# Two-layer AdaLN transformer: order of the input normalisation in the set-up stage

**Profile.** The page is one execution under the profiler, slowest core; times in us unless marked ns, Lnnn a source line. Parts: engine busy times, 40 slices in busy tenths (PEclk is TensorE's granted clock), DMA queues, the critical chain, the costliest instruction groups (busy, mean ns, idle before and its releaser), DMA issues. The chain is left out here.

```text
span 4510.5 us, 59751 instructions
## 1 busy us (share of the span) xinstructions
PE 3703.7 (82%) x19241; PEld 2076.6 (46%) x19241; DVE 2521.2 (56%) x6732; ACT 1970.4 (44%) x4531; POOL 1496.7 (33%) x1807
## 2 busy tenths in 40 slices
PE   6369568988799878997789887997789887998787
PEld 2245334464445534464445544465344544455433
DVE  7664557356573665447472665536574465726652
ACT  4223334544354443554345442644445443544433
POOL 4223341233422442224422442234412344224311
PEclk8579779998899988998899988998899988999889
DMA  6200131002300022002300023001310023000120
GB/s 205 83 31 13 43 73 36 14 11 51 90 13 23 22 52 68 25 11 43 88 22 13 22 46 84 14 22 43 72 37 14 11 51 90 13 23 22 43 55 5
DMA packets 207650, 191.30 MB, mean 42 GB/s; under 512 B 12993, under 2 KB 189377, under 8 KB 207306
## 3 DMA queue, kind: packets, MB, share of 16 engines
q1 hardware_dynamic: 203298, 177.94, 15.7%
q0 software_dynamic: 3328, 8.39, 0.7%
q10 hardware_dynamic: 720, 1.15, 0.1%
HBM read 121.73 MB, written 65.11 MB: 41 GB/s over the span
## 5 line engine op out<-in xcount | busy, mean ns | idle before, releaser
L2323 ACT ACTIVATE arena<-pb 128x512 f32<-128x512 f32 (+3 forms) x1536 | 672.5, 491 | 346.3 <-PE pb L1555 340.1
L2408 POOL TENSOR_TENSOR arena<-arena,small 128x512 f32<-128x512 f32 x256 | 284.5, 1114 | 483.0 <-DVE small L1733 482.4
L2152 ACT ACTIVATE arena<-arena,small 128x256 f32<-128x256 f32 x512 | 256.0, 501 | 425.7 <-DVE small L1716 421.2
L2572 POOL TENSOR_SCALAR_AFFINE_SELECT arena<-arena 128x256 f32<-128x256 f32 x512 | 218.7, 430 | 622.0 <-ACT arena L2323 619.4
L2007 DVE TENSOR_REDUCE arena<-pb 128x1 f32<-128x512 f32 x512 | 333.3, 681 | 118.1 <-PE pb L1530 116.4
L1572 PE MATMUL pb<-arena,v 128*17 128x512 f32 (+3 forms) x3072 | 373.9, 514 | 25.9 <-POOL arena L2572 18.0
L1555 PE MATMUL pb<-arena 98*128 98x512 bf16 (+3 forms) x1152 | 351.0, 343 | 15.4 <-ACT arena L2323 10.6
L1716 DVE CUSTOM_DVE_ANT_0 arena<-pb,wmask 128x256 f32<-128x256 f32 x512 | 195.9, 420 | 245.8 <-PE pb L1272 235.2
L1999 DVE TENSOR_REDUCE arena<-pb 128x4 f32<-128x512 f32 x256 | 172.8, 688 | 224.4 <-PE pb L1521 221.7
L1272 PE MATMUL pb<-arena 128*128 128x256 f32 x1024 | 283.5, 402 | 6.3 <-issue 4.9
L1650 PE MATMUL pb<-xh,w1T 128*128 128x512 f32 x512 | 265.5, 660 | 8.6 <-DVE xh L1873 8.6
(11 more groups left out here) (356 smaller groups left out, 7714.4 us busy)
## 6 DMA issues: line engine op xcount, KB each, us to landing
split_q<-arena SPq DMA_DIRECT2D x384, 64.0 KB
arena<-split_q SPq DMA_DIRECT2D x64, 384.0 KB, 5.4
split_k<-arena SPq DMA_DIRECT2D x192, 64.0 KB
arena<-split_k SPq DMA_DIRECT2D x24, 384.0 KB, 6.5
xn<-h_d SPq DMA_DIRECT2D x8, 1024.0 KB, 11.5
xt<-in_x SPq DMA_DIRECT2D x16, 512.0 KB, 3.9
heavy_d<-arena SPq DMA_DIRECT2D x8, 1024.0 KB, 13.4
xn<-heavy_d SPq DMA_DIRECT2D x8, 1024.0 KB, 5.5
```

The lines of the kernel that those rows point to most:

```text
L2152: ins = s.activation(pm[n % 3][:, j], sm[n % 2][:, j], ACT.Exp, bias=nmx[:, 2 * sl + j:2 * sl + j + 1], scale=-1.0, accum_out=sml[:, 2 * s ...
L2323: s.activation(pp[pn % 4][:, h % 2, 0:w_], bank[n % 3][:, 0:w_], ACT.Exp).then_inc(a_exp1, 1)
L2408: g.tensor_tensor(pm[n % 3], pm[n % 3], rcl[:, 2 * sl:2 * sl + 2].unsqueeze(2).broadcast_to([P, 2, 2 * P]), ALU.mult).then_inc(p_norm0, 1)
L2572: g.affine_select(out=p2, in_=p2, pattern=[[0, 2], [1, P]], compare_op=ALU.is_ge, fill=0.0, base=0, channel_multiplier=-1).then_inc(p_tri, 1)
```

**Old kernel.**

| what | us |
|---|---|
| median of 3 runs | 4511.43 (4509.07 to 4513.11) |
| time of the profiled execution | 4512.3 |
| its span in the profile | 4510.5 |
| busy: TensorE, VectorE, ScalarE, GpSimd | 3703.7, 2521.2, 1970.4, 1496.7 |
| end of the last shift of the set-up stage (129.28 + 4.50) | 133.78 |
| first instructions behind the barrier | 139.94 |

**Reference program.**

```python
mod = (_silu(L0_c) @ L0_wmod).reshape(L0_c.shape[0], 6, 1, -1)
sa, ca, ga, sb, cb, gb = (mod[:, i] for i in range(6))
h = _layernorm(x, axis=-1) * (1 + ca) + sa
# in the routing of the attention, for two tokens (queries; keys and values):
s = jnp.einsum('bnd,d->bn', h, tok)
```

**Change tried.** The variance of element u + 2 stands directly behind its statistics, ahead of the taking of columns. ScalarE copies the scores of u - 1 between the two half normalisations of u + 1, ahead of its first column. TensorE forms the modulation's twelve remaining columns in three portions, in rounds 3, 4 and 5, each behind that round's rows, where it formed all in round 3 ahead of the rows; VectorE copies them in round 6 instead of round 4.

```diff
@@ VectorE, round u
                     if u + 2 < B:
                         statistics(u + 2)
+                        variance(u + 2)
                     take_turned(2 * u)
                     take_turned(2 * u + 1)
-                    if u + 2 < B:
-                        variance(u + 2)
                     modulate(u)
...
-                    if u == 4:
-                        v.wait_ge(t_mod, 2)
+                    if u == 6:
+                        v.wait_ge(t_mod, 4)
                         count(v.tensor_copy(modc[:, :, :].rearrange("p j b -> p (j b)"), bank[6][:, 0:6 * KD * B]))
@@ ScalarE, round u
                     for h in range(2):
                         if u + 1 < B:
                             normalize(u + 1, h)
+                        if u and h == 0:
+                            take_scores(u - 1)
                         take_turned(2 * u + h)
-                    if u:
-                        take_scores(u - 1)
@@ TensorE
-                def columns_of(parts):
-                    for j, (blk, part) in enumerate(parts):
+                def columns_of(parts, first=0):
+                    for j, (blk, part) in enumerate(parts, first):
...
                     if u == 3:
                         t.wait_ge(in_mod, 32)
                         t.wait_ge(v_set, mark["md0"])
-                        columns_of(MODC)
                         t.wait_ge(v_set, mark["row0"])
-                        rows_of(1)
-                    elif 4 <= u < 8:
-                        t.wait_ge(a_rows, u - 3)
+                    if 3 <= u:
+                        if u > 3:
+                            t.wait_ge(a_rows, u - 3)
                         rows_of(u - 2)
+                    if 3 <= u < 6:
+                        columns_of(MODC[2 * (u - 3):2 * (u - 2)], 2 * (u - 3))
```

**After the run.** Change in run time: -0.49%.

The changed kernel took 4492.57 us (median of six, 4483.05 to 4500.38) against 4512.57 us. The medians lie 20.0 us apart; the ratio over all runs is 0.9951, interval 0.9935 to 0.9968, so some 22 us less (14 to 29 by the interval). The set-up stage became 24 us shorter: the first instruction behind its barrier starts at 115.99 instead of 139.94 us.

A forecast was written before the change was run, and what follows sets the result against it. The prediction took a serial VectorE and GpSimd loop, 13.0 us a round, to bound the set-up stage before the change. It summed 8 + 8.6 - 2 - 2 to about 12.5 us saved of 4510: 4499 us, range 4492 to 4509.

The forecast's parts named there:

- The offset ahead of the shift: Set-up rounds: VectorE's offset directly follows the modulation, just ahead of GpSimd's shift, taking about 0.2 instead of 4.5 us.
- The variance's wait: Set-up rounds: the variance must wait until ScalarE has normalised both halves; this new chain bounds a round at 10.3 us.
- TensorE's ring: Set-up rounds: dots of 5.9 us, turn, ScalarE and columns form a loop as long as the 10.3 us chain.
- the rest of the power: Set-up rounds: GpSimd's power, begun early, still adds 0.4 us to the round's chain ahead of the modulation.
- The portions of the columns: Modulation columns in portions of 2.7 us instead of one 8.1 us piece: the round with VectorE's 9.77 us stall saves 8.6.
- The last rounds: End of set-up: two later rounds with portions lose 1 us each, and about 1 us is lost at the end.
- the forecast 16.6: Set-up gain before the deductions of 2 and 2 us: 8 from three shorter rounds, 8.6 from the stalled round.
- Late transfers: Set-up stage: if transfers arrive late, or the shift holds the statistics, the time is about 4506 us.

**Why the prediction was right in direction and too small.**

**The main cause.** The kernel became some 22 us faster because the set-up stage (up to the first barrier of all engines, eight rounds of one batch element each) ends 24.0 us earlier, and that comes from two parts together: the variance directly behind its statistics, and ScalarE's copies of the routing scores between the two half normalisations. With these two and the modulation's columns left in one piece the stage ended at 115.2 us, against 116.0 with the whole change and 139.9 before. The early variance alone gave 15.2 us (124.7). The loop of VectorE and GpSimd then turned faster, but in rounds 2 to 6 TensorE's dots (the matmuls of the scores) still waited some 2.75 us for copied scores, and rounds 2 and 3 took 9.3 and 9.9 us. With the copies moved up that wait fell to 0.36 us in round 2, and these rounds took 8.3 us. The gains do not add up: with the variance put back alone 13.2 us were left, and 15.2 and 13.2 are more than 24.0.

**Where the forecast fell short.** It expected some 12.5 us, 11.5 fewer than the stage gave. Two of its steps failed. It put a wait of the variance on the path that this kernel does not have, which was worth 4.0 us at the stage's end; and it took 4 us off for the rounds from the fourth on, of which the last one alone gained 5.4 us; the other 7.5 us arose there. Both are taken up below. That the forecast came as near as it did is in part luck, as 8.6 of its 12.5 us stood on a part that was worth nothing beside the other two.

**The offset ahead of the shift: right.** The prediction had the offset, a small VectorE operation of 128x8 behind the modulation, reach its operands just ahead of GpSimd's shift, 0.2 instead of 4.5 us, except behind round 0's modulation, where two casts stand between. Measured: 0.15 to 0.16 us five times, and 4.52 us behind the casts, as the shift had started 0.11 us earlier (30.65 and 30.76). The Trainium skill, "SBUF — State Buffer", section "Who interferes with whom", says that a VectorE instruction with two SBUF inputs contends with a GpSimd instruction that reads SBUF for a shared pair of ports, that the pair is an exclusive lock, and that issue order decides which of the two blocks. For the offset the traces agree: which of the two started first decided between 0.15 and 4.5 us. The worth of this step in the whole stage is less than its 4.3 us a round: with the two small casts put ahead of the offset in each of rounds 0 to 5, rounds took 11.85 us, yet the stage ended only 3.6 us later.

**The variance's wait: wrong.** The prediction put on the path that "the variance must wait until ScalarE has normalised both halves", and got rounds of 10.3 us (its terms add up to 10.4); the description of the kernel ahead of it, which calls this "the element ahead", has the same fault. The kernel waits for `r_xhat >= 2 * (u - 1)`, u being the element of the variance. The semaphore counts two halves per element, so the wait is for element u - 2, which used the same small buffers and has long been normalised; the prediction had element u - 1. Rounds 2 and 3 took 8.3 us, in which VectorE is never idle. So TensorE's ring, which the prediction took to be as long as 10.3 us, did not bound them either: the dots took 3.71 us in round 2 where the prediction had 5.9. The 0.4 us that the prediction added for the rest of the power did not show either: the modulation behind it took 2.27 us. With the wait lengthened to what the prediction assumed, VectorE idled 2.80 us ahead of the variance's last operation, rounds took 10.0 us and the stage ended 4.0 us later: the chain was added up well, but it is not in this kernel.

**The portions of the columns: wrong as a cause.** The prediction gave 8.6 us to forming the modulation's columns in three portions, for the 9.77 us that VectorE stalled behind the one piece. That stall did go, but with the columns in one piece and the other two parts kept, the stage ended at 115.2 us, no later than the 116.0 us with portions. In round 3 ScalarE then waits 8.87 us for a weight (8.99 with portions), and VectorE's 6.56 us for the turned columns takes the place of its 6.62 us for the input of element 7. Without the early variance a round free of the stall did count: with the variance put back, 13.2 us were gained, 10 of them from that round. Whether the portions would be worth something where the inputs come earlier was not tried.

**The last rounds: mis-sized.** The prediction took off 2 us for portions in rounds 4 and 5 and 2 more at the end, for 1 of which it gave no reason; for the moved score copies it put down no gain there. The run with the longer wait holds its other steps, and there the gain at the shift's start in round 4 was 14.9 us (93.71 before, 78.83), near the forecast 16.6. It then did not fall to 12.5: it was 14.6 in round 6 (116.23 before, 101.60) and 20.0 in round 7 (129.28 before, 109.28). With the wait as it is, another 4.0 make 24.0. The last round shows why: from shift to shift it took 13.05 us before (116.23 to 129.28) and 7.68 after (97.66 to 105.34). The dots that stand ahead of its turning are the rows that differ, first before, then after:

```profile
117.25 5.29 PE L592 MATMUL pb<-hTf,arena 128*2 128x512 f32 x8 [4.15 <-ACT xh L527]
```

```profile
94.61 1.88 PE L591 MATMUL pb<-hTf,arena 128*2 128x512 f32 x4
...
96.72 1.88 PE L591 MATMUL pb<-hTf,arena 128*2 128x512 f32 x4 [0.23 <-ACT hTf L519]
```

Before, they waited 4.15 us for score copies and took 5.29 us; after, they started without a wait, ahead of the shift of round 6, and took 3.99 us from first to last. So of the 5.4 us some 4 are the wait for the copies and 1.3 the shorter dots. Here are the dots of rounds 5 and 6 in windows, first before, then after (busy time of TensorE, its weight loads, VectorE, ScalarE and GpSimd, then the granted clock, DMA share and GB/s):

```profile
104.00:117.00 13.00, 8.86 (x28) 2.85 (x28) 9.51 (x5) 7.71 (x17) 7.98 (x3) 0.87 0.25 83
117.00:127.00 10.00, 8.90 (x28) 2.89 (x28) 1.61 (x3) 4.03 (x8) 3.74 (x1) 0.83 0.32 106
```

```profile
84.00:94.00 10.00, 8.62 (x41) 4.08 (x42) 2.30 (x3) 8.26 (x18) 4.51 (x1) 1.00 0.39 131
94.00:102.00 8.00, 7.69 (x33) 2.92 (x31) 4.31 (x5) 6.12 (x12) 4.34 (x1) 1.00 0.07 22
```

After, TensorE was granted 1.00, its 2.4 GHz level, throughout, where the mean had been 0.87 and 0.83, with part of the time at 1.2 GHz; its share of busy time ahead of these dots was larger (8.62 of 10 us, against 8.86 of 13). The prediction carried the dots over at 5.9 us; at 1.00 the same eight matmuls took 3.6 to 4.0 us.

**Late transfers: partly so.** The prediction named late transfers as what might eat more than half of the gain (4506 instead of 4499 us). They took part of a larger one. By the shift of round 4 the changed kernel was 24.3 us ahead (93.71 against 69.39); then the rounds up to the shifts of 5 and 6 took 16.6 and 11.7 us, where they had taken 13.0 and 9.5, and 18.6 us were left before the last round. In this stretch VectorE waited 6.62 us for the input of element 7 and ScalarE 4.64 us for a store of scores. With two loads of 1 MB each issued ahead of the rounds, the waits for the weight and for the input of element 7 went and the stage ended 5.2 us earlier still, at 110.7 us; the wait for the store stayed at 4.05 us. So faster compute ran into the DMA in rounds 3 to 5. It also hid part of what the variance's wait costs: by round 4 the longer wait cost 9.4 us (78.83 against 69.39), at the end 4.0.

**What stays open.** The portions were not tried alone, nor the score copies alone; their parts of the 13.2 us that they give together without the early variance are read from the trace only. Of the scatter behind the barrier the cause is open: in the profiled executions the part behind it took 4382.7 us after the change and 4370.6 before. The load of the second element's h stands 18.7 us earlier after the change (657.26 to 638.52) and that of the last 11.2 us (3773.03 to 3761.83), while with the longer wait, whose stage ended 4.0 us later, the last one started at 3749.86.

**What to carry to other kernels.**

A tiny VectorE operation with two SBUF inputs that started 0.1 us behind a long GpSimd operation on SBUF took as long as that one, 4.5 us instead of 0.15; place it directly behind the instruction that releases GpSimd, with nothing between. Before a semaphore wait is put into a chain, work out which element its count stands for. When a loop is shortened, look for the next ring and for the transfers that the old pace had hidden: here moving up the copies that gate TensorE was worth 9.5 us, the collision of offset and shift 3.6, and removing a visible stall of 9.8 us was worth nothing once another wait covered it.

**What the hardware showed that was not expected.**

The variance's last operation, a `tensor_scalar` of 128x8 in SBUF with one SBUF tensor as input, took 1.24 us instead of 0.17 where a shift was running (45.83 to 47.07, the shift from 42.50 to 47.04): it too ended only with the shift. The statistics beside the same shift took 2.70 us as ever. The Trainium skill, "SBUF — State Buffer", section "Who interferes with whom", lists `tensor_scalar` among the operations that can take the ports shared with GpSimd, when their operands meet certain conditions; the 1.24 us agree with it.

A store of 8 KB of scores held ScalarE for 4.64 us, until 82.85 us. It had been issued at 72.99 us, behind two loads of 1 MB, one of 0.5 MB and a store of 1 MB, issued from 70.57 us on; the DMA moved 301 and 369 GB/s in the windows from 71 to 78 and 78 to 85 us. The Trainium skill, "DMA: Bandwidth & Descriptors", section "Queues, rings and completion order", says that each DMA engine consumes descriptors in the order of its ring; the late landing agrees with it, and no run here put this store on another queue.
